# Moving part of VectorE's work beside a state scan to ScalarE, TensorE and PSUM

**Trace summary.** One profiled execution on the slowest core, in us unless ns is written; L12 is line 12 of the kernel. 1 busy time (PEld: TensorE's weight loads), 2 busy tenths in 40 slices (PEclk: granted clock), 3 DMA queues, 4 the chain that ended last, 5 costly groups with the idle time before them and its releaser, 6 DMA issues.

```text
span 1549.3 us, 21811 instructions
## 1 busy us (share of the span) xinstructions
PE 1444.4 (93%) x6451; PEld 728.4 (47%) x6451; DVE 1111.5 (72%) x1220; ACT 1225.9 (79%) x1873; POOL 985.0 (64%) x566
## 2 busy tenths in 40 slices
PE   8788898889877888999999999999999999999997
PEld 5444545545544543444444444444444444444443
DVE  1497999998999967899998555555555555555553
ACT  2787787787774588888888888888888888888885
POOL 1077887787797665766676556655566556656664
PEclk9889999999999999999999999999999999999999
DMA  3022222222132100111110000000000000000000
GB/s 92 21 58 65 50 69 69 51 70 67 50 74 68 39 28 15 41 53 44 55 53 17 8 7 1 0 1 8 1 0 1 7 0 0 0 1 8 0 0 7
DMA packets 39571, 46.34 MB, mean 30 GB/s; under 512 B 5836, under 2 KB 37310, under 8 KB 39486
## 3 DMA queue, kind: packets, MB, share of 16 engines
q1 hardware_dynamic: 39486, 45.30, 11.0%
HBM read 43.57 MB, written 1.71 MB: 29 GB/s over the span
## 4 chain that ended last, share of the span: by engine, by line
PE 50%; POOL 24%; issue 17%; DVE 5%; ACT 3%; DMA 1%; POOLq 0%; SPq 0%; DVEq 0%; ACTq 0%
POOL m_lo L1293 12%; PE ysum L1117 7%; PE ysum L1118 7%; PE ysum L1119 7%; PE pair L1108 7%; PE pair L1110 7%; PE pair L1109 7%; POOL hc L776 7%; PE pair L1503 2%; DVE hs L764 1%; POOL rs L417 1%; POOL dt_q L601 1%; PE ysum L680 1%; POOL yb L637 1%; PE post L787 1%
## 5 line engine op out<-in xcount | busy, mean ns | idle before, releaser
L1293 POOL TENSOR_TENSOR m_lo<-m,m_hi 128x990 f16<-128x990 f32 x288 | 620.6, 2156 | 368.9 <-ACT m_hi L1206 368.0
L1200 ACT ACTIVATE m<-pair,b_T 128x495 f32<-128x495 f32 x768 | 488.6, 674 | 120.3 <-PE pair L1110 119.5
L1206 ACT CAST m_hi<-m 128x990 f16<-128x990 f32 x384 | 387.8, 1010 | 22.2 <-DVE m L1287 21.5
L1287 DVE TENSOR_TENSOR m<-m,pre 128x990 f32<-128x990 f32 x216 | 255.0, 1184 | 175.6 <-ACT m L1200 164.3
L1287 DVE TENSOR_TENSOR m<-m,post 128x990 f32<-128x990 f32 x168 | 198.7, 1185 | 148.7 <-ACT m L1200 148.5
L1117 PE MATMUL ysum<-m_hi,w_all 128*128 128x495 f16 x768 | 287.6, 375 | 9.8 <-POOL m_lo L1293 6.7
L1108 PE MATMUL pair<-x_hi,w_all 128*128 128x495 f16 (+1 forms) x768 | 286.9, 374 | 2.1 <-DVE yb L872 1.4
L1119 PE MATMUL ysum<-m_hi,w_all 128*128 128x495 f16 x768 | 286.9, 374 | 0.0
L1109 PE MATMUL pair<-x_lo,w_all 128*128 128x495 f16 (+1 forms) x768 | 286.7, 373 | 0.0
L1110 PE MATMUL pair<-x_hi,w_all 128*128 128x495 f16 (+1 forms) x768 | 286.6, 373 | 0.0
L1118 PE MATMUL ysum<-m_lo,w_all 128*128 128x495 f16 x768 | 286.5, 373 | 0.0
(11 more groups left out here) (266 smaller groups left out, 1365.8 us busy)
## 6 DMA issues: line engine op xcount, KB each, us to landing
cs<-c_rows SPq DMA_DIRECT2D x128, 185.5 KB, 3.0
stage<-in_L_ffn_w_dram SPq DMA_DIRECT2D x32, 512.0 KB, 3.9
out_dram<-o_rows SPq DMA_DIRECT2D x6, 192.0 KB
rows<-in_x_dram SPq DMA_DIRECT2D x1, 704.0 KB, 8.4
rows<-in_x_dram SPq DMA_DIRECT2D x1, 512.0 KB, 6.7
wrow<-in_L_tok_W_dram SPq DMA_DIRECT2D x1, 320.0 KB, 2.8
out_dram<-o_rows SPq DMA_DIRECT2D x5, 55.5 KB
rows<-in_x_dram SPq DMA_DIRECT2D x1, 256.0 KB, 3.5
```

The lines of the kernel that those rows point to most:

```text
L1200: act.activation(m[j % BUFS][:, h, :], up_bank[j % 2][h][:, 0:WIDE], ACT.Gelu, scale=1 / (XSCALE * WSCALE), bias=b1_T[:, bass.ds(BLOCKS * ...
L1206: act.copy(m_hi[j % BUFS][:], m[j % BUFS][:]).then_inc(hi_ready, 1)
L1287: dve.tensor_tensor(m[j % BUFS][:], m[j % BUFS][:], bank[:, 0:WIDE].unsqueeze(1).broadcast_to([P, HALVES, WIDE]), ALU.mult).then_inc(m_rea ...
L1293: eng.tensor_tensor(m_lo[j % BUFS][:], m[j % BUFS][:], m_hi[j % BUFS][:], ALU.subtract).then_inc(lo_ready[LO_ON[j]], 1)
```

**Starting point.**

| what | value |
|---|---|
| time of the profiled execution | 1551.22 us |
| its span | 1549.3 us |
| TensorE busy | 1444.4 us (93%) |
| VectorE busy | 1111.5 us (72%) |
| ScalarE busy | 1225.9 us (79%) |
| GpSimd busy | 985.0 us (64%) |
| VectorE busy in tenths, slices 5 to 14 of 40 | 9 9 9 9 9 8 9 9 9 9 |
| TensorE busy in tenths, last 24 slices | 9 in all but the last |

**Computes.**

```python
h = _L0_tok_ref(x, ...)                       # convolution, batch norm, relu: (8, 371, 128)
h = h + _L0_attn_ref(_layernorm(h), ...)      # first layer norm
h = h + _L0_ffn_ref(_layernorm(h), ...)       # third layer norm (the second is inside the attn part)

# inside _L0_attn_ref
dbc = jnp.einsum('bli,ei->ble', xc, x_proj_w)
delta, B_mat, C_mat = dbc[..., :1], dbc[..., 1:17], dbc[..., 17:]
delta = jax.nn.softplus(delta @ dt_w.T + dt_b)
dA = jnp.exp(delta[..., None] * A[None, None])
x_c = (delta * xc)[..., None] * B_mat[:, :, None, :]
_, h = lax.associative_scan(_scan_combine, (dA, x_c), axis=1)
y = jnp.einsum('blis,bls->bli', h, C_mat)

# inside _L0_ffn_ref
probs = jax.nn.softmax(x @ router_w + router_b, axis=-1)
top_w, top_idx = jax.lax.top_k(probs, 42)
top_w = jax.nn.softmax(top_w, axis=-1)
```

**Modification.** The first norm (sequences 2 to 7) and the third norm (all sequences) are centred on TensorE: their matmul uses the matrix cen_ln, the identity minus 1/128, in place of the matrix of 1/128, so that PSUM holds the centred value. ScalarE copies it to SBUF and squares it from PSUM; VectorE's subtraction goes. The routing's normalization of 3 x 64 values moves from one VectorE instruction to three ScalarE activations with a scale; VectorE keeps two instructions on 3 columns and a memset. The remainder of the B and C split is written back into the PSUM bank pre rather than into the tile rest, and the next matmul into pre (dt0) waits until the low part has been read too; several slots of this chain move. In the start of ScalarE's program, b_c_mid goes ahead of first_silu_z. Declarations of tiles and semaphores are left out of the diff, and the entry for center3 leaves TAIL.

```diff
@@ -257,6 +256,7 @@
             sb(n, [P, 1]) for n in ("rstd", "gain", "veps", "bn_log", "bn_r0", "bn_r0sq", "bn_step"))
+        cen_ln = sb("cen_ln", [P, P])
         front = ExitStack()
@@ -420,13 +420,13 @@
         WHEN = {
-            "dbc": 0, "b_c_high": 0, "b_c_rest": 3, "dt0": 1, "dt_abs0": 4, "dt1": 3, "dt_abs1": 7, "b_c_mid": 6,
-            "b_c_low": 14, "dt_exp": 8, "dt_rec": 8, "dt_s": 9, "dt_squares": 15, "series1": 17, "series2": 21, "delta": 25,
-            "dx": 27, "mean1": 7, "center1": 10, "sq1": 10, "var1": 12, "rsqrt1_scalar": 14, "rsqrt1_vector": 18, "newton1": 15,
+            "dbc": 0, "b_c_high": 0, "b_c_rest": 2, "dt0": 3, "dt_abs0": 6, "dt1": 5, "dt_abs1": 8, "b_c_mid": 3,
+            "b_c_low": 4, "dt_exp": 8, "dt_rec": 8, "dt_s": 9, "dt_squares": 15, "series1": 17, "series2": 21, "delta": 25,
+            "dx": 27, "mean1": 7, "sq1": 10, "var1": 12, "rsqrt1_scalar": 14, "rsqrt1_vector": 18, "newton1": 15,
             "root1": 15, "norm1": 16, "x_in0": 20, "raw0": 21, "x_in1": 21, "raw1": 23, "z_in0": 25, "raw2": 27,
             "z_in1": 29, "raw3": 31, "silu": 31, "sum_up": 5, "gate": 4, "mean2": 6, "center2": 8, "sq2": 9,
             "var2": 8, "rsqrt2_scalar": 10, "rsqrt2_vector": 12, "newton2": 12, "root2": 11, "norm2": 12, "out_proj": 14, "residual": 17,
-            "mean3": 15, "center3": 19, "sq3": 17, "var3": 19, "rsqrt3_scalar": 20, "rsqrt3_vector": 23, "newton3": 23, "root3": 24,
+            "mean3": 15, "sq3": 17, "var3": 19, "rsqrt3_scalar": 20, "rsqrt3_vector": 23, "newton3": 23, "root3": 24,
             "norm3": 24, "logits": 26, "x_high": 28, "x_low": 30, "top": 29, "exp": 26, "probs": 30, "exp_again": 27,
@@ -460,7 +460,7 @@
                     pe.wait_ge(ev["dtabs_ready"], done(2 * b - 1))
-                pe.matmul(bank[:, 0:T], ones_ln[:], tokens(hT, b), start=True, stop=True).then_inc(ev["mean1"], 1)
+                pe.matmul(bank[:, 0:T], cen_ln[:], tokens(hT, b), start=True, stop=True).then_inc(ev["mean1"], 1)
             if hit(at, "var1"):
@@ -492,7 +492,7 @@
                         pe.wait_ge(ev["drow_ready"], done(b))
-                        pe.wait_ge(ev["rest_ready"], done(b))
+                        pe.wait_ge(ev["bc_ready"], done(b))
                     else:
@@ -501,8 +501,10 @@
             if hit(at, "sq1"):
-                act.wait_ge(ev["cen1_ready"], done(b))
-                act.activation(sq1[:], cen1[:], ACT.Square).then_inc(ev["sq1_ready"], 1)
+                act.wait_ge(ev["mean1"], done(b))
+                act.wait_ge(ev["xn1_ready"], done(b - 1))
+                act.copy(cen1[:], bank[:, 0:T]).then_inc(ev["cen1_ready"], 1)
+                act.activation(sq1[:], bank[:, 0:T], ACT.Square).then_inc(ev["sq1_ready"], 1)
             if hit(at, "rsqrt1_scalar"):
@@ -540,7 +542,7 @@
                 act.wait_ge(ev["rest_ready"], done(b))
-                act.copy(bc[q][64:128, :], rest[64:128, :]).then_inc(ev["bc_mid_ready"], 1)
+                act.copy(bc[q][64:128, :], pre[64:128, 0:T]).then_inc(ev["bc_mid_ready"], 1)
             for h in range(HALVES):
@@ -574,10 +576,6 @@
             bank = in_bank(b)
-            if hit(at, "center1"):
-                dve.wait_ge(ev["mean1"], done(b))
-                dve.wait_ge(ev["xn1_ready"], done(b - 1))
-                dve.tensor_tensor(cen1[:], tokens(hT, b), bank[:, 0:T], ALU.subtract).then_inc(ev["cen1_ready"], 1)
             if hit(at, "rsqrt1_vector"):
@@ -585,11 +583,11 @@
                 dve.wait_ge(ev["bc_hi_ready"], done(b))
-                dve.tensor_tensor(rest[:], pre[:, 0:T], bc[q][:], ALU.subtract).then_inc(ev["rest_ready"], 1)
+                dve.tensor_tensor(pre[:, 0:T], pre[:, 0:T], bc[q][:], ALU.subtract).then_inc(ev["rest_ready"], 1)
             if hit(at, "b_c_low"):
 
                 dve.wait_ge(ev["bc_mid_ready"], done(b))
-                dve.tensor_tensor(bc[q][96:128, :], rest[96:128, :], bc[q][96:128, :], ALU.subtract
+                dve.tensor_tensor(bc[q][96:128, :], pre[96:128, 0:T], bc[q][96:128, :], ALU.subtract
                                   ).then_inc(ev["bc_ready"], 1)
@@ -798,7 +796,7 @@
                 pe.wait_ge(ev["h_ready"], done(b))
-                pe.matmul(post[:, 0:T], ones_ln[:], tokens(hT, b), start=True, stop=True).then_inc(ev["mean3"], 1)
+                pe.matmul(post[:, 0:T], cen_ln[:], tokens(hT, b), start=True, stop=True).then_inc(ev["mean3"], 1)
             if hit(at, "var3", when):
@@ -828,8 +826,10 @@
             if hit(at, "sq3", when):
-                act.wait_ge(ev["cen3_ready"], done(b))
-                act.activation(sq3[:], cen3[:], ACT.Square).then_inc(ev["sq3_ready"], 1)
+                act.wait_ge(ev["mean3"], done(b))
+                act.wait_ge(ev["xn3_ready"], done(b - 1))
+                act.copy(cen3[:], post[:, 0:T]).then_inc(ev["cen3_ready"], 1)
+                act.activation(sq3[:], post[:, 0:T], ACT.Square).then_inc(ev["sq3_ready"], 1)
             if hit(at, "rsqrt3_scalar", when):
@@ -852,6 +852,10 @@
 
+                act.wait_ge(ev["srec_ready"], done(b))
+                for i in range(3):
+                    last = act.activation(qn[:, i, 0:EXPERTS], ex[:, i, :], ACT.Copy, scale=srec[:, i:i + 1])
+                last.then_inc(ev["qn_ready"], 1)
                 act.wait_ge(ev["qn_ready"], done(b))
@@ -882,10 +886,6 @@
                                          in1=tokens(hT, b), op0=ALU.add, op1=ALU.add).then_inc(ev["h_ready"], 1)
-            if hit(at, "center3", when):
-                dve.wait_ge(ev["mean3"], done(b))
-                dve.wait_ge(ev["xn3_ready"], done(b - 1))
-                dve.tensor_tensor(cen3[:], tokens(hT, b), post[:, 0:T], ALU.subtract).then_inc(ev["cen3_ready"], 1)
             if hit(at, "rsqrt3_vector", when):
@@ -896,14 +896,10 @@
                 dve.wait_ge(ev["ew_ready"], done(b - 1))
-                dve.reciprocal(wrec[:], ssum[:]).then_inc(ev["srec_ready"], 1)
-                dve.wait_ge(ev["srec_ready"], done(b))
-                dve.scalar_tensor_tensor(out=srec[:], in0=wrec[:], scalar=-2.0, in1=wrec[:], op0=ALU.mult, op1=ALU.add
-                                         ).then_inc(ev["nsrec_ready"], 1)
+                dve.memset(qn[:, :, EXPERTS:QCOLS], 1.0)
+                dve.tensor_scalar(wrec[:], ssum[:], -1.0, None, ALU.mult).then_inc(ev["nsrec_ready"], 1)
                 dve.wait_ge(ev["nsrec_ready"], done(b))
-
-                dve.tensor_tensor(qn[:, :, 0:EXPERTS], ex[:], over_experts(srec[:]), ALU.mult)
-                dve.memset(qn[:, :, EXPERTS:QCOLS], 1.0).then_inc(ev["qn_ready"], 1)
+                dve.reciprocal(srec[:], wrec[:]).then_inc(ev["srec_ready"], 1)
             for r in range(ROUNDS):
@@ -1425,6 +1421,9 @@
             pool.memset(ones_row[:], -1.0).then_inc(ones_ready, 1)
+            pool.wait_ge(ones_ready, 1)
+            pool.wait_ge(ident_ready, 2)
+            pool.tensor_tensor(cen_ln[:], ident[:], ones_ln[:], ALU.subtract).then_inc(ones_ready, 1)
@@ -1632,10 +1631,10 @@
             dt_scalar(act, 0, "b_c_high")
+            dt_scalar(act, 0, "b_c_mid")
             first_silu_z(act, 0)
             act.preload_act_table_set("natural_log_exp_and_others")
             dt_scalar(act, 0, "dt_abs0")
-            dt_scalar(act, 0, "b_c_mid")
             dt_scalar(act, 0, "dt_abs1")
```

More of the change, by code:

```diff
@@ L243, in whole @@
         raw = sb("raw", [P, 2 * HALVES, T])
-        rest = sb("rest", [P, T])
         dt_pos, dt_abs, dt_rec, dt_q0 = (
@@ L355, in whole @@
             "dtrec_ready", "dts2_ready", "dtsq_ready", "dtquad_ready", "dA_ready", "sq2_ready", "sq3_ready", "xhi_ready", "ex_ready",
-            "ew_ready", "cw_hi_ready", "comb_ready", "bc_hi_ready", "bc_mid_ready",
+            "qn_ready", "ew_ready", "cw_hi_ready", "comb_ready", "bc_hi_ready", "bc_mid_ready",
             *(f"{n}{i}" for n in ("r0_steps", "r0_squared", "step_ready") for i in (1, 2, 3)))}
@@ L360, in whole @@
             "y_ready2", "cen2_ready", "h_ready", "cen3_ready", "xn3_ready",
-            "top_ready", "srec_ready", "nsrec_ready", "qn_ready",
+            "top_ready", "srec_ready", "nsrec_ready",
             "low_found", "low_dropped", "wm_ready", "wsum_ready", "wrec_ready", "bc_ready", "cw_big_ready",
@@ L1557, in _ @@
             pe.wait_ge(out_copied, 2)
-            pe.wait_ge(ones_ready, 3)
+            pe.wait_ge(ones_ready, 4)
             pe.wait_ge(pick_ready, 1)
```

**Estimate beforehand.** The prediction took VectorE to bound the scan and TensorE the expert passes. Savings of 31 us less 10 us (9 for stalls, 1 at the start) gave 21 us, so 1528.5 us, range 1518 to 1541 us.

**Outcome.** The edit hardly moved the run time (+0.43%).

The changed kernel takes 1556.83 us, the median of 7 runs (1554.93 to 1560.96), against 1550.23 us for the kernel before in the same comparison. The ratio is 1.0043 with a 95% interval of 1.0033 to 1.0054, so the change makes the kernel slower by 0.4%. The profiled execution took 1557.26 us and has a span of 1555.4 us, 6.1 us more than before.

What follows compares the result with a forecast made beforehand.

Steps and rivals of the forecast that it cites:

- That VectorE bounds the scan: Scan: VectorE, busy 56.69 and 55.40 us of 60, sets the pace, so work removed shortens it nearly one for one.
- That ScalarE has room for the work: Scan: ScalarE can take 1.9 us more a sequence, having waited 12.5 us for VectorE's probabilities in four sequences.
- the two subtractions: First and third norm: removing each one's subtraction from VectorE saves 0.52 us a sequence.
- The sum of VectorE's savings: Seven sequences inside the scan, six with the first norm: 4.5 us a sequence, about 31 us in all.
- The low part of the split: B and C split on VectorE: with its source in PSUM, 1.53 us falls to about 0.52, gaining 1.0 us.
- the small step on 3 columns: Routing's normalization on VectorE: a new step of 0.3 us replaces one of 0.89 us, saving 0.59 us a sequence.
- The multiplication of 192 columns: Routing's normalization: moving this multiplication off VectorE saves 1.88 us a sequence.
- 9 us taken off for new stalls: Scan: longer activation chain and earlier split slots make VectorE wait, 1.3 us a sequence, 9 us in all.
- the chain of six activations: Before VectorE's first dropping round: three added activations, about 1.0 us; only a 1.70 us scan covers all six, 2.0 us.
- later than allowed for: Start of the kernel: 1 us taken off for the longer chain there.
- The strongest way to the other side: Scan: added ScalarE work delays decays and split; VectorE waits 5.5 us a sequence against 4.5 saved, 1557 us; slower: chance 0.03.

**Why the prediction was wrong.**

The prediction was 1528.5 us (1518 to 1541), 21 us faster; the measured time is 1556.83 us against 1550.23 us, 6.6 us slower.

**The main cause.** The slots that the change gave to the split of B and C and to the step size cost more than everything else in it saves. With those slots moved alone, and no other work on any engine, the kernel took 1577.48 us against 1551.82 us. The full change without its part on the split took 1540.12 us against 1550.77 us, and that part alone took 1567.13 us. So the change consists of 10.7 us gained by the probabilities and the norms and 16.4 us lost by the split's part; together a loss of 5.7 us, where 6.6 us were measured.

**That VectorE bounds the scan.** This was right. With only the probabilities moved to ScalarE, VectorE's busy time in the scan stage fell by 10.8 us, and the kernel by 9.7 us (1541.06 us against 1550.77 us).

**That ScalarE has room for the work.** This was right for the probabilities, which gained nearly one for one. With the norms alone moved, the kernel took 1549.78 us against 1550.77 us, and the interval of the ratio, 0.9985 to 1.0005, holds no difference; the 1.04 us a sequence counted for the two subtractions were not gained. Part of that is known: VectorE's busy time fell by 4.3 us and not by 6.8 us, with the unchanged low part of the split 1.6 us longer, and its time without work rose by 2.6 us.

**The sum of VectorE's savings, 4.5 us a sequence and 31 us in all.** Measured were 24.0 us less busy time. The low part of the split did fall by 1.0 us, from 1533 to 554 ns. But the small step on 3 columns, put at 0.3 us, took 905 ns, as much as the 890 ns of the step it replaced, so 0.6 us a sequence, 4.1 us in all, was no gain. Another 2.4 us is a matter of counting. By their rows the subtractions, the multiplication and the shortened low part took 26.4 us less in the scan stage, but the record of a short VectorE instruction overlaps those of its neighbours: one subtraction of the kernel before began at 335.72 us and is recorded with 0.51 us, yet the next instruction began at 336.15 us. So removing it frees less than its row says. The multiplication of 192 columns, counted at 1.88 us, took 1.84 us in the mean of the seven sequences; in the eighth, after the scan and with GpSimd idle, it took 0.36 us, so what it costs depends on what runs beside it.

**The step that failed: 9 us taken off for new stalls.** The prediction named the stalls of the split's earlier slots but put them, together with the chain of six activations, at 1.3 us a sequence. VectorE's time without work in the scan stage rose from 32.3 to 59.1 us, by 26.9 us. Without the split's part it was 34.7 us, so it was the earlier slots that were priced far too low; the longer chain made VectorE wait only 1.8 us in all for the activations ahead of the first dropping round. The difference between forecast and result is these terms: 7.0 us less saved, 17.9 us more stalls, a first scan that started 0.6 us later than allowed for, and 1.6 us after the scan that was not in the sum, together 27.1 us. That is the 21 us forecast as a gain plus the 6.1 us by which the profiled span grew. The 0.6 us is within what the start varies by between executions; the 1.6 us after the scan comes with the moved probabilities.

**How the order makes the stalls.** Three waits carry 20.5 of the 26.9 us in the changed kernel. VectorE asks for the high part one slot earlier, right after a stretch in which ScalarE has loaded two activation tables (1.28 us each), and waits 9.6 us in all instead of 1.4 us. The step size's matmuls wait until the low part has been read, and the second of them stands behind a sum that waits for VectorE; ScalarE waits 15.9 us for them instead of 4.3 us, and VectorE's scans wait 7.7 us for the decays, which ScalarE makes later. That second wait takes both causes: it was 1.3 us with the split's part alone, and none was recorded with all the work added to ScalarE and the old order. And the second norm's matmul stands behind them on TensorE, for which VectorE waits 6.1 us instead of 1.5 us. What is shown is that the order as a whole costs; no single instruction of it was shown to be the cause. Moving the second step-size matmul forward by one slot in the changed kernel cut ScalarE's wait for those matmuls to 5.2 us, and the kernel took 1561.84 us, 5.0 us more than the changed kernel, with TensorE's granted clock in the scan stage at 0.93 instead of 0.96.

**What stays open.** Of the moved slots, those of the split alone cost 11.0 us (1561.74 us against 1550.76 us) and those of the step size alone 3.3 us (1554.05 us), but both cost 25.7 us. The traces suggest TensorE's clock for the excess of 11.4 us. With both halves, four sequences had the second norm's four matmuls at 2.84 us instead of 1.52 us, and the time from the fourth scan's start to the fifth's was 6.8 to 7.2 us there and 3.8 us in the two others with the same work: some 13 us in all. In the one of the four where the matmuls were compared one by one, that time grew by 2.94 us, and the slower matmuls of the sum, the step size and the norm account for all of it. With the step size's slots alone one sequence had it, with the split's alone one (2.68 us for the four matmuls) and two in part (1.84 and 1.75 us), and in the changed kernel one. No run held the clock fixed, so that it explains the excess is argued and not shown, and why it fell in some sequences and not in others is open.

**The strongest way to the other side.** The prediction's sentence for it said that ScalarE's added work delays the decays and the split, with 1557 us. The time was met by coincidence, for the reason fails: with all the added work and the old order the kernel was faster, 1540.12 us. The added work delays the decays only together with the new order, as said above.

**What to carry to other kernels.**

When a change saves work on the bounding engine and also reorders what the engines do, price the order by itself: follow each moved piece on every in-order queue to what stands in front of it and what now stands behind it, and compare that with the waits that the trace already shows there. A bounding engine that gets less work only helps if the pieces that it hands over and receives do not come later. A short instruction should be priced by a row of its own kind in the same stage, not by its size.

**What the runs showed of the hardware.**

How long a small VectorE instruction takes here depends on its operands and on what GpSimd does. The first fence is VectorE and the second GpSimd in the timeline of the changed kernel:

```profile
362.65 1.13 DVE L900 TENSOR_SCALAR wrec<-ssum 128x3 f32<-128x3 f32 x1
362.67 0.06 DVE L899 MEMSET qn<- 128x6 f32 x1
363.82 0.18 DVE L902 RECIPROCAL srec<-wrec 128x3 f32<-128x3 f32 x1
```

```profile
362.14 1.62 POOL L774 TENSOR_TENSOR hc<-hs,cs 128x742 f32<-128x742 f32 x1
363.72 1.76 POOL L631 TENSOR_TENSOR dx<-delta,xc 128x742 f32<-128x742 f32 x1
```

The 3-column step starts at 362.65 and ends at 363.78 us, where GpSimd's instruction ends (363.76 us). Over its 8 executions it took between 157 and 1136 ns. In the six that met a GpSimd instruction it ended within 0.04 us of that instruction's end, and 157 ns is what it took with GpSimd idle. The step that it replaced ended with GpSimd's instruction in six of its eight executions too, which is why the new one saved nothing. The reciprocal of the same 3 columns took 175 or 176 ns each time, whatever GpSimd did. The low part of the split took 545 to 1777 ns with both inputs in SBUF, the 545 ns with GpSimd idle, and 552 to 554 ns with one input in PSUM, in every execution. The Trainium skill, in "SBUF — State Buffer", section "SBUF: two separate sides", says that VectorE and GpSimd share a pair of ports as an exclusive lock, which a VectorE instruction takes if it has two SBUF inputs (where GpSimd's instruction reads SBUF) or runs in a mode that uses two ports, and that the other engine is blocked for the whole instruction. By that rule, this trace agrees: 1.13 us for the step that ended with GpSimd's, and 554 ns for the one that reads PSUM. The step has only one SBUF tensor as input, so by that rule it would have to run in such a mode, which no run here shows.

The second surprise is TensorE's clock when it waits for VectorE. With the slots moved alone, the mean granted clock in the scan stage was 0.92 against 0.95 before. It was at its lower level after 4 us in which TensorE had been busy for 2.37 us, with no single wait longer than 1.32 us; after a like stretch in the sequence before, busy for 2.59 of 4 us, it was full. So many short waits of TensorE for VectorE can be followed by slower matmuls, for which VectorE then waits itself.
